# Splitting the softmax row sums of the last attention group between VectorE and GpSimd

## The diff under test

Only the last group is changed. VectorE now sums tiles 8 to 15 in seven additions into a new buffer `half_sum`: tiles 8 to 11 (three additions) before it inverts and normalises the group ahead, tiles 12 to 15 (four) behind that. GpSimd adds tiles 0 to 7 (seven additions) and then `half_sum` (the eighth). VectorE's two `sum_last` additions are left out in this group. TensorE's last `denominators` waits for GpSimd's eighth addition instead of the thirteenth, and also for VectorE's addition to `acc` of the group ahead. The other 63 groups are as they were.

```diff
+    HALF = KT // 2
+        half_sum = m.sb("half_sum", [P, 2, CH])
+        half_done = m.sem("half_done")
+        def final(g):
+
+            return isinstance(g, int) and g == GROUPS - 1
...
             def denominators(g, c):
-                pe.wait_ge(add_done, ADDS * g)
+                if isinstance(g, int) and g == GROUPS:
+                    pe.wait_ge(add_done, ADDS * (g - 1) + HALF)
+                    pe.wait_ge(acc_done3, g - 1)
+                else:
+                    pe.wait_ge(add_done, ADDS * g)
...
+            def sum_half(g, low, high):
+
+                for s in range(low, high):
+                    dve.wait_ge(exp_done, KT * g + s + 1)
+                    need(dve, half_done, s - HALF - 1)
+                    first = probs[:, 2 * HALF:2 * HALF + 2, :] if s == HALF + 1 else half_sum[:, :, :]
+                    nc.vector.tensor_tensor(half_sum[:, :, :], first, probs[:, 2 * s:2 * s + 2, :], ALU.add).then_inc(half_done, 1)
...
+                if final(g):
+                    sum_half(g, HALF + 1, HALF + 4)
                 if within(g - 1, GROUPS):
                     invert(g, c)
                     normalise(g, c)
+                if final(g):
+                    sum_half(g, HALF + 4, KT)
                 if within(g + 1, GROUPS):
                     spread_rows(g, c)
-                if within(g, GROUPS):
+                if within(g, GROUPS) and not final(g):
                     sum_last(g, 0)
                 if within(g - 1, GROUPS):
                     add_output(g, i, c)
                 if within(g, GROUPS):
-                    sum_last(g, 1)
+                    if not final(g):
+                        sum_last(g, 1)
                     mix_experts(g, i, c)
...
-                for n in range(1, PLAIN + 1):
-                    if n < PLAIN:
+                plain = HALF if final(g) else PLAIN
+                for n in range(1, plain + 1):
+                    if n < plain:
                         pool.wait_ge(exp_done, KT * g + n + 1)
                         term = probs[:, 2 * n:2 * n + 2, :]
+                    elif final(g):
+                        pool.wait_ge(half_done, KT - HALF - 1)
+                        term = half_sum[:, :, :]
                     else:
```

## What the kernel has to compute

```python
scores = jnp.einsum('bhqd,bhkd->bhqk', q, k) * scale
attn = jax.nn.softmax(scores, axis=-1)
out = jnp.einsum('bhqk,bhkd->bhqd', attn, v)
out = out.transpose(0, 2, 1, 3).reshape(b, s, H * DH)
out = out @ w_out.T + residual
```

## The kernel as it stood

| what | value |
|---|---|
| profiled execution | 3075.65 us, span 3073.7 us |
| TensorE busy (matmul) | 2855.4 us, 93% |
| VectorE busy | 2358.6 us, 77% |
| GpSimd busy | 2435.9 us, 79% |
| ScalarE busy | 1455.4 us, 47% |
| GpSimd `sums<-sums,probs`, 704 times | 1786.2 us, mean 2537 ns |
| VectorE `pair_sum<-pair_sum,probs`, 64 times | 144.9 us, mean 2264 ns |
| 3046.00 to 3061.10 us: TensorE matmul / GpSimd busy | 0.00 / 14.24 us, granted clock 0.57 |
| 3061.10 to 3066.00 us: granted clock of TensorE | 0.50 |

### Profiler output for the unedited kernel

How to read it: one execution, slowest core, us unless ns; L and a number is a source line. 1 busy time by engine, 2 the same in 40 slices (tenths; PEclk the granted TensorE clock), 3 DMA queues, 4 the chain that set the end, 5 groups by cost and what they waited for, 6 DMA issues and landing times.

```text
span 3073.7 us, 51637 instructions
## 1 busy us (share of the span) xinstructions
PE 2855.4 (93%) x17540; PEld 1574.6 (51%) x17540; DVE 2358.6 (77%) x2619; ACT 1455.4 (47%) x1812; POOL 2435.9 (79%) x1193
## 2 busy tenths in 40 slices
PE   7944888996999999999999999999999999999996
PEld 4411444553555555555555555555555555555553
DVE  6645666665888888888888877888888888888873
ACT  3333666663444555444444544444455444454442
POOL 2158333333999999989998998999899999999997
PEclk9955899996999999999999999999999999999998
DMA  7887555557020202020211202020202020211100
GB/s 270 318 303 250 180 195 190 198 188 205 18 61 18 63 18 61 25 62 18 61 41 39 61 23 57 27 61 18 62 18 63 25 62 18 61 44 35 47 11 23
DMA packets 138244, 269.02 MB, mean 88 GB/s; under 512 B 17753, under 2 KB 71897, under 8 KB 133474
## 3 DMA queue, kind: packets, MB, share of 16 engines
q1 hardware_dynamic: 124898, 221.29, 23.7%
q0 software_dynamic: 7296, 20.98, 2.1%
q10 hardware_dynamic: 5760, 23.07, 2.0%
HBM read 135.25 MB, written 125.83 MB: 85 GB/s over the span
## 4 chain that ended last, share of the span: by engine, by line
PE 72%; POOL 2%; DVE 1%; issue 1%; DMA 0%; ACT 0%; POOLq 0%; SPq 0%; ACTq 0%; DVEq 0%
PE s_bank L974 28%; PE s_bank L955 23%; PE a_bank L939 8%; PE s_bank L961 7%; PE s_bank L1007 4%; POOL sums L1177 2%; PE s_bank L982 2%; DVE maxes L1060 1%; PE s_bank L995 0%; DMA k_hl<-qk_scratch 0%; ACT probs L1043 0%; POOLq L776 0%; POOL y_in L1164 0%; SPq L864 0%; SPq L868 0%
## 5 line engine op out<-in xcount | busy, mean ns | idle before, releaser
L1177 POOL TENSOR_TENSOR sums<-sums,probs 128x1024 f32<-128x1024 f32 x704 | 1786.2, 2537 | 66.7
L1060 DVE TENSOR_REDUCE maxes<-a_bank 128x2 f32<-128x1024 f32 x1024 | 1198.6, 1223 | 131.7 <-PE a_bank L939 129.9
L1043 ACT ACTIVATE probs<-s_bank 128x1024 f32<-128x1024 f32 x1024 | 1049.8, 1027 | 236.4 <-PE s_bank L961 129.4
L974 PE MATMUL s_bank<-probs,v_sb 128*64 128x512 f32 x4096 | 925.1, 594 | 0.3 <-ACT probs L1043 0.3
L955 PE MATMUL s_bank<-q_hl,k_hl 64*128 64x512 f32 x6144 | 901.6, 398 | 9.9 <-ACT probs L1043 9.8
L955 PEld LDWEIGHTS s_bank<-q_hl,k_hl 64*128 64x128 f32 x6144 | 516.2, 185 | 233.7 <-ACT probs L1043 162.1
L974 PEld LDWEIGHTS s_bank<-probs,v_sb 128*64 128x64 f32 x4096 | 286.3, 137 | 508.8 <-issue 478.4
L1047 ACT ACTIVATE o_raw<-s_bank 128x512 f32<-128x512 f32 x64 | 38.3, 598 | 1013.6 <-PE s_bank L974 1013.6
L939 PE MATMUL a_bank<-k_hl,q_hl 64*128 64x512 f32 x2048 | 418.1, 403 | 24.3 <-DMA k_hl<-qk_scratch 18.0
L961 PE MATMUL s_bank<-row_max,ones_row 64*128 64x512 f32 x2048 | 404.8, 390 | 0.0
L752 POOL TENSOR_TENSOR by_sin<-turned,sin_sb 128x512 f32<-128x512 f32 x128 | 162.8, 1272 | 272.9 <-ACT turned L633 272.6
(11 more groups left out here) (113 smaller groups left out, 2114.7 us busy)
## 6 DMA issues: line engine op xcount, KB each, us to landing
qk_scratch<-hi SPq DMA_DIRECT2D x128, 256.0 KB, 2.0
qk_scratch<-lo SPq DMA_DIRECT2D x128, 256.0 KB, 2.1
q_hl<-qk_scratch SPq DMA_DIRECT2D x256, 128.0 KB, 2.7
k_hl<-qk_scratch SPq DMA_DIRECT2D x64, 512.0 KB, 8.8
v_scratch<-v_c SPq DMA_DIRECT2D x8, 2048.0 KB, 7.4
v_sb<-v_scratch SPq DMA_DIRECT2D x64, 256.0 KB, 10.9
slot_rows<-zeros ACTq DMA_DIRECT2D x8, 1280.0 KB, 9.6
rows<-slot_rows SPq DMA_DIRECT2D x80, 128.0 KB, 2.4
```

The costliest lines, as they stand in the source:

```text
L974: mm = nc.tensor.matmul(own(c, 0)[DH * u:DH * (u + 1), 0, :], v_sb[w][:, u, s, :], probs[:, 2 * s + u, :], start=(s == 0), stop=(s == KT - 1))
L1043: nc.scalar.activation(probs[:, 2 * s:2 * s + 2, :], own(c, s)[:, :, :], ACT.Exp, scale=SCALE).then_inc(exp_done, 1)
L1060: nc.vector.tensor_reduce(maxes[:, :, s // 4, s % 4:s % 4 + 1], a_bank[s % 2][:, :, :], AX.X, ALU.max).then_inc(max_done, 1)
L1177: nc.gpsimd.tensor_tensor(total[:, :, :], probs[:, 0:2, :] if n == 1 else total[:, :, :], term, ALU.add).then_inc(add_done, 1)
```

## A guess before measuring

GpSimd's chain of 13 additions was taken to set the end of the tail. 12.5 us saved less 3.5 us of delays gives 9 us; with up to 1 us more lost, 8.4 us off: 3068.6 us, between 3065.8 and 3071.4 us.

## On the chip

Change in run time: -0.29%.

The kernel after takes 3067.89 us (median of 8 runs, 3064.8 to 3069.47) against 3076.54 us of the kernel before (8 runs, 3072.88 to 3078.94): ratio 0.9971, 95% interval 0.996 to 0.9982, so 8.65 us less. The profiled execution took 3068.63 us, its span is 3066.8 us.

A forecast was written before the change was run, and what follows sets the result against it.

The forecast's parts named there:

- Five additions at 2.5 us: Last group's chain on GpSimd: five additions fewer, 5 x 2.5 = 12.5 us go away.
- additions of the two engines exclude each other: Tail: VectorE's and GpSimd's additions take turns; three or four more delays of 1.0 us each, 12.5 - 3.5 = 9 us.
- up to 1 us more at the start: GpSimd's start behind 3025 us: if VectorE also holds it up, up to 1 us more is lost.
- one or two delays of 1.0 us from VectorE's first three additions: GpSimd's chain: one or two VectorE additions of the first part stand inside it, each a delay of 1.0 us.
- four delays of 1.0 us from VectorE's last four: GpSimd's chain: all four VectorE additions of the second part stand inside it, each a delay of 1.0 us.
- VectorE finished some 5 us ahead of the end of GpSimd's eighth addition: End of the chain: GpSimd's eighth addition ends near 3052.5 us, VectorE's seventh some 5 us ahead of it.
- The tail behind the denominators: From the denominators to the last addition: keeps its form and price, no faster clock, as TensorE is idle before.
- The way in which the gain could have been lost: GpSimd's eight additions each held to 3.40 us, start 2 us later: chain ends 3057 us, time 3073; chance 0.14 within 0.2%.

## Afterwards

### Why the prediction was right, and where its account was off

The forecast was 3068.6 us; measured were 3067.89 us, with a saving of 8.65 us where 8.4 was forecast.

The main cause of the gain is that GpSimd adds eight times in the last group instead of thirteen, and that nothing but this chain held the end. From GpSimd's last addition of the group ahead to TensorE's last denominators the kernel took 38.51 us before and 29.51 us after. Five additions at 2.5 us are 12.5 us; 9.0 us of them arrived. TensorE's value products, the other work that stands ahead of the denominators, end 4.4 us ahead of them in the kernel after.

The prediction said that the rest would be lost because additions of the two engines exclude each other. That holds. With VectorE's seven additions left out, GpSimd's chain ended 24.27 us behind the same start instead of 29.47: they cost 5.2 us. With the same seven additions made, but the partial sum kept in PSUM, so that six of them read one SBUF operand instead of two, the stretch was 25.13 us: 4.4 us of the 5.2 are gone, VectorE's last four took 5.1 us instead of 13.21, and GpSimd's additions beside them 2.38 us instead of 3.17. In that kernel the first of the seven still read two SBUF operands, and though it wrote to PSUM it held an addition of GpSimd to 3.24 us; the last read one and wrote to SBUF, and held nothing. So it is the second SBUF operand that makes the engines take turns. Before the change the two additions of VectorE had cost 1.8 us in the same chain (one addition of GpSimd at 3.40 us and one at 3.16, against 2.37), so the new loss is 5.2 - 1.8 = 3.4 us. The prediction had 3.5 us and up to 1 us more at the start; its 8.4 us of saving takes 4.1 us of loss, which it does not work out further.

The total came close, but its parts were not what the prediction said, so part of the agreement is luck. It counted one or two delays of 1.0 us from VectorE's first three additions, up to 1 us more at the start, four delays of 1.0 us from VectorE's last four, and had VectorE finished some 5 us ahead of the end of GpSimd's eighth addition. Measured were 1.8 us from the first three, which met GpSimd's one-element copy (1.16 us instead of 0.14), the indirect load (1.51 instead of 0.99) and the first addition (2.70 instead of 2.41). The last four cost three delays of 0.8 us (GpSimd's fifth to seventh addition, 2.4 us) and 1.0 us ahead of the eighth, in which GpSimd waited for VectorE's last one. VectorE's seventh addition ended 2.4 us ahead of the eighth's end, not 5. The step that failed is the claim that VectorE would be done early, so that GpSimd would not wait for it. The prediction priced the turns for GpSimd only, though the kernel before had shown an addition of VectorE at 3.05 us instead of 1.22. In turns VectorE's four last additions took 3.2 to 3.3 us each (13.21 us for four), and they could start only at 3038.23 us, behind the normalising of the group ahead.

How near VectorE is to setting the end shows in the kernel that made all seven additions behind the normalising: GpSimd then waited 3.8 us for VectorE's sum and the stretch grew from 29.51 to 31.26 us (3022.49 to 3053.75 us). The three additions that stand ahead of the reciprocal are thus worth about 1.8 us in these two executions, which the medians don't resolve: 0.9972 (0.9963 to 0.9982) of the time before against 0.9971 (0.996 to 0.9982).

The tail behind the denominators got no faster, as forecast. TensorE stood without work for 4.4 us instead of 15.4, its granted clock was 0.54 over 3053 to 3059 us and 0.50 from there on, the lower of its two levels (1.2 and 2.4 GHz), and the four denominators took 2.00 us as before. In the two kernels with a shorter wait they were faster: 1.32 us at a granted clock of 0.77 behind 2.5 us without work (partial sum in PSUM), and 0.88 us at 1.00 with no wait (VectorE's additions left out). The projection took 3.70 us instead of 3.37: in the kernel before the granted clock rose in its last microsecond (0.50 up to 3068 us, 0.70 over 3068 to 3069), and here it stayed at 0.50. The way in which the gain could have been lost, every one of GpSimd's eight additions held to 3.40 us, did not come: four of the eight took under 2.4 us.

### What to carry to other kernels

When work is moved from GpSimd to an idle VectorE, and both engines read SBUF operands as here (fp32 additions of 128x1024, VectorE's with two SBUF inputs), price the moved work in turns and for both engines. Here an addition taken off GpSimd removed 2.5 us, each addition of GpSimd that had to wait its turn for one of VectorE's last four gave 0.8 us back, and VectorE's own 1.22 us turned into 3.2 to 3.3. Then ask whether the slowed VectorE still ends first: here GpSimd waited 1.0 us for it. Keeping the partial sum in a free PSUM bank took all but one of the collisions away (4.4 us in the profiled stretch). Measure a tail from an event that both kernels share: the two profiles were already 1.7 us apart ahead of it, a fifth of what the change brought.

### What was not expected of the hardware

VectorE's additions held not only GpSimd's additions but also its small operations: the copy of one element per partition took 1.21 us instead of 0.18 by GpSimd's timeline, and the indirect load of 128 rows, which reads its row numbers from SBUF, 1.51 us instead of 0.99. The copy ended at 3027.94 us, right behind VectorE's addition, which ran from 3026.67 to 3027.89 us. In the kernel without VectorE's part both were back at 0.19 and 0.99 us, and in the four other profiles none of the 64 copies took over 0.21 us and none of the 64 loads over 1.05. So even an operation this small was held until VectorE's addition ended; which access of the copy or of the indirect load it was, no run here tells apart.
